# A routed feed-forward layer around attention: expert rows sorted densely, 39 pairs of tile and expert, inner layer transposed

### What does this kernel compute?

```python
x = L0_attn_x                                       # (4, 1024, 128) float32
x = x + 0.5 * ffn(layernorm(x))                     # expert layer 0
x = x + attention(layernorm(x))                     # 16 heads of 8, causal
x = x + 0.5 * ffn(layernorm(x))                     # expert layer 1, the same weights

def ffn(x):                                         # x: 4096 rows of 128
    aff = x @ centroids.T                           # 8 experts
    eid = argmax(aff)
    alpha = sigmoid(sum(x * centroids[eid]))
    xln = norm(x) * ln_g[eid] + ln_b[eid]
    for e in range(8):                              # w1[e]: 128 x 512, w2[e]: 512 x 128
        h = relu(xln @ w1[e] + b1[e])
        ffn += (eid == e) * (h @ w2[e] + b2[e])
    return x + alpha * ffn
```

### Which lines change?

The rows are sorted by expert with no padding, so there are 32 full tiles, and a tile is worked on once for each expert that has rows in it: 39 pairs of tile and expert, fixed in number. All 32 tiles are gathered at the start into a buffer of their own, transposed once, and each pair's result is added in place into the gathered tile with a factor that is zero for rows of another expert. The inner layer is computed transposed (`w1` in four pieces as the stationary operand), so that its result needs no transposes; SyncE copies the pair's `w1` (256 KB) from one place in SBUF to one of four buffers for each pair. The gain and bias of the norm are multiplied into `w1` and `b1` once. The padding's part of the sorting chain goes; the one-hot step moves ahead of the wait for the first power; constants and zero fills move to other engines and places; the mask's lower half is copied by DMA. The diff, cut:

```diff
+            link(nc.vector.tensor_tensor(eq[:], affv, over_e(sh.mx[:]), ALU.is_equal))
...
+            nc.vector.tensor_tensor(onehot[:], cand[:], over_e(sh.rows[:, :, EXPERT]), ALU.is_equal) \
+              .then_inc(onehot_ready, 1)
             dve.wait_ge(rstd_ready, NCHUNK)
             nc.vector.tensor_tensor(score[:], sh.mx[:], norm.rstd[:], ALU.mult).then_inc(score_ready, 1)
...
-            link(nc.vector.tensor_tensor(gt[:], cum[:, :, NT - 1:NT].to_broadcast([P, E, NT]),
...
-            link(nc.vector.tensor_reduce(ntiles[:], gt[:], axis=AX.X, op=ALU.add))
-            link(nc.vector.tensor_tensor_scan(upto[:], sh.ones8[:], ntiles[:], 0.0, ALU.mult, ALU.add))
-            link(nc.vector.tensor_tensor(base[:], upto[:], ntiles[:], ALU.subtract))
-            link(nc.vector.tensor_scalar(base[:], base[:], float(P), None, ALU.mult))
...
-            link(nc.vector.tensor_tensor(t1[:], t1[:], base[:].rearrange("p (o e) -> p o e", o=1)
-                                         .to_broadcast([P, NT, E]), ALU.add))
...
-            for c in range(1 + f, NCHUNK):
-                second_power(c)
             if f == 0:
-                clears = [nc.gpsimd.memset(q_op[:], 0.0) for q_op in sh.q_op]
-                link(clears[-1])
+                second_power(1, 2)
+            second_power(2, 4)
+            pool.wait_ge(scale_ready, NCHUNK)
+            back_numbers(nc, link, sh, norm, second, std_y, std_xn, range(NT), back_ready)
...
+            for i in range(NT):
+                if i >= NGATHER:
+                    pool.wait_ge(gathered[i % NGATHER], 16 * (i // NGATHER))
+                nc.gpsimd.indirect_dma_start(xg[:, slot_of(i), :], None, sh.row_dram,
...
+            for i in range(NT):
+                pool.wait_ge(out_ready, i + E)
+                nc.gpsimd.indirect_dma_start(result, bass.IndirectOffsetOnAxis(ap=target[:, i:i + 1], axis=0),
...
+        @blk.sync
+        def _(sp):
+            if f == 0:
+                sp.wait_ge(scaled, E)
+            for p in range(PAIRS):
+                e = expert_of(sp, p)
+                if p >= NW:
+                    sp.wait_ge(h_ps, p - NW + 1)
+                sp.dma_start(w1[p % NW][:], sh.w1[:, bass.ds(e, 1), :].rearrange("p o f -> p (o f)")) \
+                  .then_inc(w1_loaded[p % NW], 16)
...
+            def low_hidden(p):
+                e = expert_of(act, p)
+                act.wait_ge(h_ps, p + 1)
+                if p >= NH:
+                    act.wait_ge(out_ps, p - NH + 1)
+                for c in range(2):
+                    ins = nc.scalar.activation(hT[p % NH][:, c * P:(c + 1) * P], hidden(p, c),
+                                               ACT.Relu, bias=sh.b1T[:, c, bass.ds(e, 1)])
+                ins.then_inc(low_ready, 1)
...
+            for p in range(PAIRS):
+                if p + 3 < NT:
+                    transposed(p + 3)
+                if p + 2 < PAIRS:
+                    low_hidden(p + 2)
+                if p + 3 < NT:
+                    half_of(p + 3)
...
+                for c in (2, 3):
+                    ins = nc.vector.tensor_scalar(hT[p % NH][:, c * P:(c + 1) * P], hidden(p, c),
+                                                  sh.b1T[:, c, bass.ds(e[p], 1)], 0.0, ALU.add, ALU.max)
+                ins.then_inc(high_ready, 1)
+            if f == 0:
+                dve.wait_ge(sh.inner_loads, 16 * INNER_LOADS)
+                for i in range(E):
+                    nc.vector.tensor_scalar(sh.w1[:, i, :], sh.w1[:, i, :], sh.cgbT[:, E + i:E + i + 1], None, ALU.mult) \
+                      .then_inc(scaled, 1)
+                link = serial(dve, sh.dve_steps)
+                for q_op in sh.q_op:
+                    link(nc.vector.memset(q_op[:], 0.0))
...
+                if p + 2 < PAIRS:
+                    high_hidden(p + 2)
...
+                nc.vector.tensor_scalar(masked_alpha[p % 2][:], row[:, EXPERT:EXPERT + 1], sh.pair_mark[:, p:p + 1],
+                                        row[:, ALPHA:ALPHA + 1], ALU.is_equal, ALU.mult).then_inc(alpha_masked, 1)
+                dve.wait_ge(out_ps, p + 1)
+                nc.vector.tensor_tensor(ffn[p % 2][:], ps_o[p % 2][:, 0:D], sh.b2bc[:, bass.ds(e[p] * D, D)], ALU.add) \
+                  .then_inc(out_summed, 1)
...
+                nc.vector.scalar_tensor_tensor(out=row[:, 0:D], in0=ffn[p % 2][:], scalar=masked_alpha[p % 2][:],
+                                               in1=row[:, 0:D], op0=ALU.mult, op1=ALU.add).then_inc(out_ready, 1)
...
+            def first_product(p):
+                e[p] = expert_of(pe, p)
+                pe.wait_ge(w1_loaded[p % NW], 16 * (p // NW + 1))
+                pe.wait_ge(xT_ready, last_tile(p) + 1)
+                if p >= 2:
+                    pe.wait_ge(low_ready, p - 1)
+                    pe.wait_ge(high_ready, p - 1)
+                rows = xnT[:, slot_at(e[p], p), :].rearrange("p o q -> p (o q)")
+                for c in range(FC):
+                    ins = nc.tensor.matmul(hidden(p, c),
+                                           w1[p % NW][:, c * P:(c + 1) * P], rows, start=True, stop=True)
+                ins.then_inc(h_ps, 1)
...
+            for i in range(3):
+                transpose_rows(i)
+            for p in range(2):
+                first_product(p)
+            for p in range(PAIRS):
+                if p + 3 < NT:
+                    transpose_rows(p + 3)
+                if p + 2 < PAIRS:
+                    first_product(p + 2)
+                second_product(p)
```

More of the change, by code:

```diff
@@ L295, in route_phase @@
         onehot = wide("onehot", BF16)
[L296 to L299, removed]
+        cum, before_tile = [sb(n, [P, E, NT], F32) for n in ("cum", "before_tile")]
+        position, lo, hi, ex, std_y, std_xn, both, score = [sb(n, [P, NT], F32) for n in
+                                                            ("position", "lo", "hi", "ex", "std_y", "std_xn", "both", "score")]
         place, lo_i, hi_i = [sb(n, [P, NT], I32) for n in ("place", "lo_i", "hi_i")]
-        ge = sb("ge", [P, SLOTS, E - 1], F32)
-        slot_e = sb("slot_e", [P, SLOTS], F32)
+        past = sb("past", [P, PAIRS, E - 1], F32)
+        pair_e = sb("pair_e", [P, PAIRS], F32)
         at_lo = sb("at_lo", [P, NT, P], BF16)
-        at_hi = sb("at_hi", [P, NT, 3, SLOTS], BF16)
-        inv = sb("inv", [P, 3 * SLOTS], F32)
-        tr, row = sb("tr", [P, SLOTS], F32), sb("row", [P, SLOTS], F32)
+        at_hi = sb("at_hi", [P, NT, 3, NT], BF16)
+        inv = sb("inv", [P, NT], F32)
         affT = [sb(f"affT{i}", [P, P], F32) for i in range(2)]
@@ new lines, in _ @@
+                if c == 1:
+                    dve.wait_ge(ex_ready, 1)
+                    nc.vector.reciprocal(sh.rows[:, :, ALPHA], ex[:]).then_inc(alpha_ready, 1)
+            ends = cum[:, 0:E - 1, NT - 1:NT].rearrange("p e o -> p o e").to_broadcast([P, PAIRS, E - 1])
+            link(nc.vector.scalar_tensor_tensor(out=past[:], in0=ends, scalar=float(N - 1), in1=sh.pair_start[:],
+                                                op0=ALU.min, op1=ALU.is_lt))
+            link(nc.vector.tensor_reduce(pair_e[:], past[:], axis=AX.X, op=ALU.add))
@@ L468, in _ @@
                     aff_transposed(s - 2)
+            rows(0)
+            if f:
+                rows(1)
             act.wait_ge(score_ready, 1)
@@ L471, in _ @@
             if f == 0:
-                fill_outputs(nc, act, serial(act, Steps(act_step)), sh, fills)
-            for c in range(NCHUNK - 1):
-                rows(c)
+                rows(1)
+                act.wait_ge(b1_ps, 1)
+                nc.scalar.activation(sh.b1T[:].rearrange("p c e -> p e c"), ps_b1[:, 0:E * FC]
+                                     .rearrange("p (e c) -> p e c", c=FC), ACT.Copy).then_inc(b1_ready, 1)
+                act.wait_ge(b1_ready, 1)
+            else:
+                rows(2)
             act.wait_ge(hi_ready, 1)
@@ L477, in _ @@
               .then_inc(hi_parts, 1)
-            rows(NCHUNK - 1)
+            if f == 0:
+                rows(2)
+            rows(3)
         @blk.sync
@@ L550, in _ @@
               .then_inc(rank_ready, 1)
+            if f == 0:
+                pe.wait_ge(sh.inner_loads, 16 * INNER_LOADS)
+                nc.tensor.matmul(ps_b1[:, 0:E * FC], sh.b1rows[:], sh.ident[0:E * FC, 0:E * FC], start=True, stop=False)
+                for e in range(E):
+                    for c in range(FC):
+                        ins = nc.tensor.matmul(ps_b1[:, e * FC + c:e * FC + c + 1], sh.w1[:, e, c * P:(c + 1) * P],
+                                               sh.cgbT[:, 2 * E + e:2 * E + e + 1], start=False,
+                                               stop=(e == E - 1 and c == FC - 1))
+                ins.then_inc(b1_ps, 1)
             pe.wait_ge(hi_ready, 2)
@@ L582, in expert_phase @@
-        GT = NX
-        GROUPS = (SLOTS + GT - 1) // GT
-        count = lambda last: SLOTS - (GROUPS - 1) * GT if last else GT
```

(157 more changed lines are left out.)

252 lines of the change are left out of this document (91 added, 161 removed).

### What did one profiled run look like?

How to read it: one execution, slowest core, us unless ns; L and a number is a source line. 1 busy time by engine, 2 the same in 40 slices (tenths; PEclk the granted TensorE clock), 3 DMA queues, 4 the chain that set the end, 5 groups by cost and what they waited for, 6 DMA issues and landing times. The chain is left out here.

```text
span 787.5 us, 17773 instructions
## 1 busy us (share of the span) xinstructions
PE 669.5 (85%) x5671; PEld 360.1 (46%) x5672; DVE 596.4 (76%) x1301; ACT 479.4 (61%) x759; POOL 383.1 (49%) x623
## 2 busy tenths in 40 slices
PE   5139999638399999999999999999999792599997
PEld 3127777425134444344434444434443281377775
DVE  7846666446398999999999999999997047466664
ACT  3724444239405787877788777888778745344442
POOL 5977777647542323233222233222332228367775
PEclk9569999959757999999999999999999996599999
DMA  9711212134711001111011111111100001211121
GB/s 269 288 55 43 52 48 45 29 108 132 234 40 45 22 26 45 46 44 30 19 44 45 46 34 26 32 46 45 30 19 4 1 1 55 79 43 49 53 48 26
DMA packets 32194, 46.23 MB, mean 59 GB/s; under 512 B 8317, under 2 KB 19738, under 8 KB 31990
## 3 DMA queue, kind: packets, MB, share of 16 engines
q1 hardware_dynamic: 27126, 35.79, 14.6%
q0 software_dynamic: 4992, 9.44, 5.1%
HBM read 30.02 MB, written 16.10 MB: 59 GB/s over the span
## 5 line engine op out<-in xcount | busy, mean ns | idle before, releaser
L1198 DVE TENSOR_REDUCE block_max<-psum 128x4 f32<-128x512 f32 x576 | 360.1, 684 | 17.4 <-PE psum L1249 7.3
L1157 ACT ACTIVATE a_probs<-psum 128x1024 f32<-128x1024 f32 (+1 forms) x320 | 285.4, 940 | 51.6 <-PE psum L1279 46.7
L1114 POOL TENSOR_SCALAR_AFFINE_SELECT a_probs<-a_probs 128x512 f32<-128x512 f32 x128 | 80.1, 638 | 246.4 <-ACT a_probs L1157 246.3
L1249 PE MATMUL psum<-k_op,q_op 64*128 64x128 bf16 (+2 forms) x1280 | 179.3, 272 | 15.4 <-PEq L752 12.4
L1304 PE MATMUL psum<-a_probs,v_aug 128*32 128x512 f32 (+3 forms) x1536 | 155.6, 497 | 2.9 <-POOL a_probs L1114 1.2
L1249 PEld LDWEIGHTS psum<-k_op,q_op 64*128 64x128 bf16 x1280 | 80.8, 96 | 155.5 <-DVE block_max L1198 126.1
L1279 PE MATMUL psum<-q_op,k_op 64*128 64x512 bf16 (+3 forms) x768 | 131.2, 330 | 3.7 <-ACT a_probs L1157 2.3
L657 DVE TENSOR_TENSOR e_hid<-psum,b_bc 128x512 f32<-128x512 f32 x78 | 53.9, 691 | 66.2 <-PE psum L696 66.2
L604 POOL DMA_INDIRECT e_xg<-row_dram,gather_row x78 | 76.4, 979 | 34.4 <-issue 19.8
L642 ACT ACTIVATE e_hT<-psum 128x512 f32<-128x512 f32 x78 | 46.6, 597 | 69.9 <-PE psum L706 69.9
L726 PE MATMUL psum<-w_sb,e_hT 128*128 x624 | 85.8, 280 | 3.0 <-ACT e_hT L642 3.0
(11 more groups left out here) (167 smaller groups left out, 751.7 us busy)
## 6 DMA issues: line engine op xcount, KB each, us to landing
row_dram<-att_sb SPq DMA_DIRECT2D x8, 524.0 KB, 2.7
q_dram<-q_parts SPq DMA_DIRECT2D x8, 384.0 KB, 2.9
k_dram<-q_parts SPq DMA_DIRECT2D x8, 384.0 KB, 3.5
q_op<-q_dram SPq DMA_DIRECT2D x32, 96.0 KB
k_op<-k_dram SPq DMA_DIRECT2D x96, 32.0 KB
q_op<-q_dram SPq DMA_DIRECT2D x96, 32.0 KB
k_op<-k_dram SPq DMA_DIRECT2D x32, 96.0 KB
x_sb<-in_x SPq DMA_DIRECT2D x4, 512.0 KB, 6.2
```

Of the source, the lines that this page charges most:

```text
L1114: nc.gpsimd.affine_select(out=block, in_=block, compare_op=ALU.is_ge, fill=0.0, base=0, pattern=[[0, 2], [0, 2], [1, P]], channel_multipli ...
L1157: nc.scalar.activation(probs[u % 2][:, pair, :, cols], scores[pair].rearrange("p (h q) -> p h q", q=QW)[:, :, cols], ACT.Exp, scale=SCALE) ...
L1198: nc.vector.tensor_reduce(places(ring[i][1]), ring_bank[i % NBANK].rearrange("p (a q) -> p a q", q=P), axis=AX.X, op=ALU.max).then_inc(rin ...
L1249: ins = nc.tensor.matmul(bank[:, col:col + width * P], q_op[g][rows, h // 2, t * P:(t + 1) * P], k_op[g][rows, h // 2, j * P:(j + width) * ...
```

### How long did it take before?

| | value |
|---|---|
| median of three runs | 788.32 us |
| profiled execution | 790.45 us, its span 787.5 us |
| PE busy, PE weight loads busy | 669.5 us (85%), 360.1 us (46%) |
| DVE, ACT, POOL busy | 596.4, 479.4, 383.1 us |
| DVE, hidden rows plus `b1`, 128x512 from PSUM (L657) x78 | 691 ns each |
| ACT, relu of 128x512 from PSUM (L642) x78 | 597 ns each |
| ACT, gain and bias of 128x128 from PSUM (L632) x78 | 458 ns each |
| DVE, `e_yo` from `e_ffn` and `e_half`, 128x128 (L679) x78 | 350 ns each |
| POOL, gather of one slot (L604) x78 | 979 ns each |
| load of one quarter of `x`, 512 KB, issue to landing, median | 6.2 us |

### Faster or slower?

New time over old: 0.9687, so faster.

The changed kernel takes 763.4 us (median of four runs, 761.5 to 764.6) against 788.3 us (four runs, 786.1 to 788.9): a ratio of 0.9687, 95% interval [0.9659, 0.9716]. That is 25 us faster; the forecast was 35 us. The profiled execution after took 764.00 us and its span is 762.3 us.

The account below looks back on a forecast made before the run. The prediction took TensorE to bound the expert phases, with VectorE perhaps setting the pace after the change. Its terms, 18 + 11 + 4 - 4 - 4 + 6 + 4 = 35 us, gave 753 us, between 735 and 773.

Parts of the forecast that it names:

- TensorE bounds the expert phases, and the loop's turns cost 11 us: Expert phases: TensorE's 2.33 us a slot falls to 2.1 us a pair, gaining 18 us; writing out the loop gains 11 us.
- VectorE may set the pace; I take 2.1 us: Expert phases: TensorE needs 1.95 us a pair, VectorE's six operations about 1.9 us with hand-overs; 2.1 us taken.
- The copies of `w1` can't keep pace: Rival, expert phases: a copy takes 3.1 instead of 2.1 us a pair, costing 78 us: 836 us; chance of slower 0.06.
- Scaling `w1` and waiting for three gathers give back 8 us, the end gains 4 us: Expert phases: scaling loses about 4 us, waiting 2 us per phase; mask steps and scatters off the end gain 4 us.
- The gathers start 6 us earlier in the first routing phase: First routing phase: without the 7.04 us fill of q_op and with a shorter chain, gathers start 6 us earlier.
- 4 us in the second routing phase: Second routing phase: one-hot step no longer behind a 3.52 us wait, plus the shorter chain, gains 4 us; row stores end last.

### Why was the prediction right in its time, and which of its steps missed?

The measured 763.4 us lies within the forecast's 735 to 773 us, 10 us above its 753. Term by term, forecast and then measured: the steps of the expert phases 29 and 24.4 us gained, their ends 4 and 2.5 us gained, their starts 8 and 3.8 us lost, the first routing phase 6 us gained and 0.1 us lost, the second routing phase 4 and 1.9 us gained. Part of the nearness is luck: the starts cost 4 us less than forecast, which hid a part of what the other terms lacked.

**The main cause of the 25 us** is in the expert phases, and it isn't the removal of the transposes alone. Before, TensorE's steps were 2.33 us, longer at the loop's turns, and 2.45 us in the mean. A second limit lay just beneath: GpSimd issued a gather and a scatter for each slot, 0.98 and 1.01 us with 0.30 us ahead of each, 2.60 us together, without a break. The lead of the first eight gathers covered the difference for nearly the whole phase. The busy times don't show this: from 57 to 150 us TensorE was busy for 91.1 of 93 us and GpSimd for 68.6, mostly because the 0.30 us ahead of each gather and scatter count as idle. The change gathers 32 tiles, one each 1.25 us, in about the first 40 us of the phase, and scatters afterwards. That lifts GpSimd's floor, and only then does less work on TensorE count. Two runs show it. Taking three of the four transposes out of the kernel before left it at 785.6 us (ratio 0.9952), its steps 92.2 us a phase instead of 93.3 and 93.2. Putting all four back into the changed kernel cost 6 us of median (769.5 against 763.4 us) and left 15.0 of the 24.4 us that the steps had gained. That the early gathers alone bring those 15 us was not run. About half of the 15 lie in the last ten steps of the two phases (24.2 and 24.0 us before, 20.4 us each with the transposes back), where the changed kernel also has no rows left to transpose.

**"TensorE bounds the expert phases, and the loop's turns cost 11 us": right on the steady step, wrong on what shortening it would give.** The forecast read 2.33 us from the chain of waits, found that the phases hold more than 39 such steps, and gave the rest to the loop's turns and to start and end. Writing out the loop in the kernel before gave 787.7 us, 0.4% faster, with the same mean step: the long steps were taken back later as waits for gathers. The steps gained 24.4 us where both terms together forecast 29, near for a reason that the forecast did not have, because the change also takes the gathers out of the slots. GpSimd's two rows per slot were there to be added up: 2.60 is more than 2.33.

**"VectorE may set the pace; I take 2.1 us": right on the engine, and near in size by luck.** The mean step is 2.13 us, a mix of about 2.0 us before VectorE sets the pace and 2.29 us after. TensorE could do 1.91 us. The forecast gave VectorE six operations of about 1.9 us together; there are five, of 1.5 us by their durations. What makes up for it is VectorE's sequencer: it reads the pair's expert number from memory into a register behind the last instruction of the pair before, and the engine stands still for 0.49 us until the read (0.30 us) and the arithmetic on it are through. From the start of a pair's first instruction to the end of its last are 1.58 us, 0.24 us of it a wait for the sum, so a pair comes to 2.06 us. Where the read takes 0.5 to 0.6 us, the engine stands still for 0.7 to 0.8 us. Reading the number earlier, and nothing else, gave 746.4 us, 17 us less. The slower reads in the second half of the phases come from the copies of `w1`: with a quarter of their bytes the reads were back at 0.305 us and the kernel took 756.5 us. That the pace turns only after 12 and 17 steps would fit a VectorE that falls behind by some 0.1 us a pair until TensorE has to wait for it; no run tests this. The Trainium skill gives in "DMA: Bandwidth & Descriptors", section "Latency and other measured facts", a floor of about 600 ns for such a read (`tensor_load`). The trace has 0.30 us where the DMA engines are idle, half the stated floor, and here the measurement decides.

**"The copies of `w1` can't keep pace": didn't happen.** A copy lands after 2.7 us in the median and has three pairs' time. What they cost is the 7 us through the register reads, which the forecast didn't have. The price of this rival was also added up wrongly: 753 and 78 are 831 us, not 836.

**"Scaling `w1` and waiting for three gathers give back 8 us, the end gains 4 us": right in kind.** The starts grew by 3.8 us together; in the first phase they hold 3.38 us of scaling. What follows the last outer product shrank by 2.5 us: 3.6 us less in the first phase, where GpSimd's mask steps had stood, and 1.0 us more in the second.

**"The gathers start 6 us earlier in the first routing phase": the step that failed.** They started 0.1 us later. The forecast left out the product of `w1` with the norm's bias, which was in the change. It is 64 passes with one column each, but each needs a 128x128 float32 weight load: 13.81 us in all, at a granted clock of 0.50 (the 1.2 GHz level). The clock was 0.99 in the mean from 10 to 22.6 us and 0.50 from there on; TensorE had stood idle for 2.35 us up to 21.54 us. ScalarE waited 9.75 us for the product, with the factor for the sorting product and half of the rows behind. With the products left out the first gather started at 41.93 instead of 48.06 us and the kernel took 757.6 us. The forecast's 6 us were there and were eaten by a term that it did not price.

**"4 us in the second routing phase": right in kind, 1.9 us in size.** The one-hot matrix was ready 3.6 us earlier, counted from the start of the phase, and the gather's row numbers 5.7 us earlier. But the store of the rows, which now ends last, landed only 0.6 us earlier, since it waits for GpSimd's row numbers, now made in one go at the end. Their five instructions take 1.1 to 1.3 us each beside VectorE's comparisons (L328, L333 and L337), and 0.26 us for the last of them in the first phase, after the comparisons. By the Trainium skill, "SBUF — State Buffer", section "SBUF: two separate sides", GpSimd and a VectorE instruction that uses the shared port pair exclude each other for whole instructions; the trace agrees with these durations. That another order of these steps would bring the rest of the 4 us wasn't tried.

### What carries over to other kernels?

Before pricing work taken off the engine that looks busiest, add up per step what every other engine issues, GpSimd's gathers and scatters above all: the largest sum is the floor, even where a head start hides it. Count the pause ahead of each issue too, as here 0.30 us that the busy time leaves out. A register read that an address needs belongs where its engine has work running or a result to wait for, not behind the last instruction of a step. And a one-column float32 product cost as much here as one of many columns: 0.216 us a pass at half the clock, where a pass of the outer product with 128 columns takes 0.111 us at the full clock. So its price went by the number of weight tiles and not by the number of columns.

### What did the runs show of the hardware that was not expected?

- A register read by VectorE's sequencer took 0.30 us in the median while the DMA engines were less than 10% busy, and 0.52 us while they were 90% or more busy, with 256 KB copies within SBUF; with 64 KB copies the median is 0.305 us.
- In the changed kernel the reads stayed slow from the turn of the pace until the copies ended (30 of 32 from the 20th to the 35th took over 0.40 us), with steps of 2.29 us in the mean, then 2.06 us and less. With the transposes back, and the same copies, none of these 32 did.
- A one-column float32 product with 128x128 weights took 13.81 / 64 = 0.216 us a pass at a granted clock of 0.50.
- A gather and a scatter of 128 rows, issued in turn by GpSimd, followed each other at 2.60 us the pair, of which 2 x 0.30 us count as idle.
- Five GpSimd instructions on 128x32 elements took 1.1 to 1.3 us each beside VectorE's comparisons; the last of them took 0.26 us where it ran after the comparisons.
